# Shared experts of a two-layer Flamingo block as one stream of chunks, with the slot table's products in parts between them

## The diff under test

- `chunk` and `back` are functions of their own. Two back products of group 0 go into the last two attention bodies (i >= NB + 3). The others follow as one stream: after each chunk the back product of the chunk before it, also across the border of two groups. The last back product of the last early group stands in `routed`, behind the gate and up products of tile 0, and the one before it behind the first transposes.
- `ranks` follows chunk (1, 0) and writes bank 1 instead of 2.
- `table` is cut into parts of eight products, two parts in layer 0 and four in layer 1, placed in group 2 after chunk (2, 0) and on, in banks that alternate (`table_bank`); DVE adds the parts up in SBUF (`found_part`, `m.found`), and `slots` reads that.
- The gather transposes of tiles 0 and 1 go to bank 2. DVE's `results` of the last early group moves into routed body 0, in an order (`read_order`) that frees banks 5 and 4 early.
- ACT's `gates` comes after its first copy of group 1 instead of ahead of the group; DVE waits for POOL's iotas three operations later.

Of the old `table`, `shared` and `group`, which stand above with their line numbers, the lines taken out are not repeated.

```diff
+def read_order(l):
+    return (1, 2, 0, 3) if l.n == 0 else (1, 0, 2, 3)
+def table_bank(part):
+    c = (part + 1) // 2
+    return (c + 1) % 2 + (0 if part % 2 else 2)
...
+                        if g == 1 and c == 0:
+                            gates(l)
...
-                        nc.scalar.copy(m.gT[:, u % 2], ps[:, 4, 0:KD * P].rearrange("p (k t) -> p k t", k=KD)
+                        nc.scalar.copy(m.gT[:, u % 2], ps[:, 2 if i < 2 else 4, 0:KD * P].rearrange("p (k t) -> p k t", k=KD)
...
+                    if i >= NB + 3:
+                        back(l, 0, i - NB - 3)
...
+            def table(l, part):
                 m = B[l.n]
+                cols, n = (2 - l.n) * l.tiles, 2 * l.FC + (part + 1) // 2
+                if part == 0:
+                    pe.wait_ge(m.tab_ready.sem, m.tab_ready.at(1))
+                if part % 2:
+                    pe.wait_ge(m.silu_ready.sem, m.silu_ready.at(n))
+                else:
+                    pe.wait_ge(m.mid_ready.sem, m.mid_ready.at(n))
+                first = part * NB // 2
+                for j in range(first, first + NB // 2):
+                    ins = mm(ps[:, table_bank(part), 0:cols], m.ohc[0:T, j], m.tab[0:T, j], start=(j == first),
+                             stop=(j == first + NB // 2 - 1))
                 ins.then_inc(m.tab_done.sem, 1)
+            def back(l, g, c):
                 a, m = A[l.n], B[l.n]
+                if c == 0 and g == 0:
                     pe.wait_ge(a.crossT_ready.sem, a.crossT_ready.at(NB))
                     pe.wait_ge(a.final_read.sem, a.final_read.at(NB))
                     pe.wait_ge(m.back_in.sem, m.back_in.at(16 * (DMAS[l.n] - 2)))
+                if c == 0 and g:
+                    pe.wait_ge(m.shared_read.sem, m.shared_read.at(GT * g))
+                pe.wait_ge(m.mid_ready.sem, m.mid_ready.at(g * l.FC + c + 1))
+                r = l.rows(c)
+                for j in range(GT):
+                    ins = mm(ps[0:T, 4 + j, 0:D], m.midT_s[0:r, c, j * T:(j + 1) * T], m.ws_back[0:r, c],
+                             start=(c == 0), stop=(c == l.FC - 1))
+                if c == l.FC - 1:
+                    ins.then_inc(m.shared_done.sem, 1)
+            def chunk(l, g, c):
+                m = B[l.n]
+                n = g * l.FC + c
+                r = l.rows(c)
+                if l.half(c):
+                    pe.wait_ge(m.silu_ready.sem, m.silu_ready.at(n - 1))
+                    pe.wait_ge(m.mid_ready.sem, m.mid_ready.at(n - 1))
+                    both(l, g, c, c % 2)
+                    return
+                for half, bank, free, done in ((0, c % 2, m.silu_ready, m.gate_done),
+                                               (1, 2 + c % 2, m.mid_ready, m.up_done)):
+                    pe.wait_ge(free.sem, free.at(n - 1))
+                    if c == 1 and l.half(l.FC - 1):
+                        pe.wait_ge(m.mid_ready.sem, m.mid_ready.at(n - 1))
+                    if g == 1 and c == 0:
+                        pe.wait_ge(m.silu_ready.sem, m.silu_ready.at(n))
+                        pe.wait_ge(m.up_copied.sem, m.up_copied.at(n))
+                    if g == 1 and c == 1:
+                        pe.wait_ge(m.ranks_read.sem, m.ranks_read.at(2))
+                    part = 2 * c - 3 if half == 0 else 2 * c - 2
+                    if g == 2 and 0 <= part < 2 * l.K:
+                        pe.wait_ge(m.tab_read.sem, m.tab_read.at(part + 1))
+                    pe.nop(nofuse=True)
+                    for k in range(KD):
+                        ins = mm(ps[0:r, bank, 0:GN], m.ws_gu[:, half, k, c * P:c * P + r],
+                                 xnT[:, k, bass.ds(g * GN, GN)], start=(k == 0), stop=(k == KD - 1))
+                    ins.then_inc(done.sem, 1)
+            def shared(l):
+                a, m = A[l.n], B[l.n]
+                for c in range(2, l.FC - 1):
+                    back(l, 0, c)
+                pe.wait_ge(a.logits_ready.sem, a.logits_ready.at(NB))
+                pe.wait_ge(a.xnT_ready.sem, a.xnT_ready.at(NB))
+                last = (0, l.FC - 1)
+                for g in range(1, l.early):
                     for c in range(l.FC):
+                        chunk(l, g, c)
+                        if (g, c) == (1, 0):
                             ranks(l)
+                        if (g, c) == (l.early - 1, l.FC - 1):
+                            return
+                        if g == 2 and 0 <= 2 * c - 1 < 2 * l.K:
+                            table(l, 2 * c - 1)
+                        back(l, *last)
+                        if g == 2 and 2 * c < 2 * l.K:
+                            table(l, 2 * c)
+                        last = (g, c)
...
+                        bank = 2 if i < 2 else 4
+                            ins = nc.tensor.transpose(ps[:, bank, k * P:(k + 1) * P], m.g[u][:, k * P:(k + 1) * P], ident)
+                    if i == 1:
+                        pe.wait_ge(m.shared_read.sem, m.shared_read.at(GT * g + 1 + read_order(l).index(0)))
+                                    else:
+                                        last_free = (m.silu_ready, m.mid_ready)[half]
+                                        pe.wait_ge(last_free.sem, last_free.at(l.early * l.FC))
+                                        pe.wait_ge(m.gT_ready.sem, m.gT_ready.at(1 + half))
+                                if i == 0 and h == 1:
+                                    pe.wait_ge(m.mid_ready.sem, m.mid_ready.at(l.early * l.FC))
+                    if i == 0:
+                        back(l, g, l.FC - 1)
+                        if i == 1:
+                            pe.wait_ge(m.shared_read.sem, m.shared_read.at(GT * l.early))
+                            if i == 0 and c % C1 == 0:
+                                j = read_order(l).index(1 + c // C1)
+                                pe.wait_ge(m.shared_read.sem, m.shared_read.at(GT * g + 1 + j))
...
+                pe.wait_ge(m.mid_ready.sem, m.mid_ready.at(l.early * l.FC - 1))
                 turn(0, 0)
+                back(l, g, l.FC - 2)
+                pe.wait_ge(m.weights_in.sem, m.weights_in.at(16 * DMAS[l.n] * (E - 1 + l.n)))
+                if l.n == 0:
+                    pe.wait_ge(m.late_in.sem, m.late_in.at(16 * DMAS[0]))
                 run_tiles(pe, l, body, 0)
...
-                for j in range(GT):
+                for j in (read_order(l) if g == l.early - 1 else range(GT)):
...
+            def found_part(l, part):
+                m = B[l.n]
+                found = ps[:, table_bank(part), 0:(2 - l.n) * l.tiles]
+                dve.wait_ge(m.tab_done.sem, m.tab_done.at(part + 1))
+                if part == 0:
+                    v_.tensor_copy(m.found, found).then_inc(m.tab_read.sem, 1)
+                else:
+                    dve.wait_ge(m.tab_read.sem, m.tab_read.at(part))
+                    dve.nop(nofuse=True)
+                    v_.tensor_tensor(m.found, m.found, found, ALU.add).then_inc(m.tab_read.sem, 1)
...
+                for g in range(2, l.early):
                     for c in range(l.FC):
+                        middle(g, c)
                         if c == 0:
+                            results(l, g - 1)
+                        for part in (2 * c - 1, 2 * c):
+                            if g == 2 and 0 <= part < 2 * l.K:
+                                found_part(l, part)
+                                if part == 2 * l.K - 1:
+                                    slots(l)
...
+                    if i == 0:
+                        results(l, l.early - 1)
```

147 lines of the change are left out of this document (45 added, 102 removed).

## The computation

```python
x = x + tanh(g_xattn[l]) * cross_attention_l(layernorm(x), ctx)
xn = layernorm(x)
logits = xn @ router                      # 8 experts; layer 0: top 1, layer 1: top 2
routed = sum over the chosen experts e of gate_e * (silu(xn @ w1[e]) * (xn @ w3[e])) @ w2[e]
shared = (silu(xn @ ws1) * (xn @ ws3)) @ ws2
x = x + tanh(g_ffn[l]) * (routed + shared)
```

## The kernel as it stood

| | us |
|---|---|
| median of 3 runs | 901.02 |
| fastest and slowest run | 899.88, 901.75 |
| the profiled execution's own time | 905.39 |
| its span, first to last instruction | 903.5 |
| TensorE busy | 849.7 (94%) |
| DVE, ACT, POOL busy | 376.5, 292.5, 176.4 |

### Its profile

The page is one execution under the profiler, slowest core; times in us unless marked ns, Lnnn a source line. Parts: engine busy times, 40 slices in busy tenths (PEclk is TensorE's granted clock), DMA queues, the critical chain, the costliest instruction groups (busy, mean ns, idle before and its releaser), DMA issues.

```text
span 903.5 us, 12816 instructions
## 1 busy us (share of the span) xinstructions
PE 849.7 (94%) x3892; PEld 601.9 (67%) x3892; DVE 376.5 (42%) x1361; ACT 292.5 (32%) x693; POOL 176.4 (20%) x202
## 2 busy tenths in 40 slices
PE   6999999999989999999959999999989999999995
PEld 5787786666656766776647888765746666666653
DVE  3689988441211222222246666558111111111117
ACT  2577774320112222122115455531012222222220
POOL 4011101121001222122020100012103333333321
PEclk9999999997998999999979999989799999999998
DMA  7266569003000011012055474400001111111126
GB/s 209 70 195 185 170 204 340 12 0 120 1 34 19 24 36 35 25 36 81 12 144 195 155 240 136 144 21 1 24 6 47 43 45 47 43 47 47 42 62 205
DMA packets 49707, 79.12 MB, mean 88 GB/s; under 512 B 6279, under 2 KB 32397, under 8 KB 49645
## 3 DMA queue, kind: packets, MB, share of 16 engines
q1 hardware_dynamic: 25936, 37.91, 13.9%
q10 hardware_dynamic: 17804, 24.91, 8.3%
q0 software_dynamic: 5904, 15.50, 5.8%
HBM read 65.43 MB, written 12.87 MB: 87 GB/s over the span
## 4 chain that ended last, share of the span: by engine, by line
PE 74%; DVE 3%; issue 2%; ACT 1%; DMA 1%; POOL 0%; SPq 0%; DVEq 0%; ACTq 0%; POOLq 0%
PE ps L1189 25%; PE ps L1204 13%; PE ps L1138 8%; PE ps L1108 7%; PE ps L1212 4%; PE ps L941 2%; PE ps L993 2%; PE ps L1020 2%; PE ps L1083 2%; PE ps L1026 2%; PE ps L1173 1%; PE ps L1059 1%; PE ps L984 1%; DMA work<-returned 1%; PE ps L971 1%
## 5 line engine op out<-in xcount | busy, mean ns | idle before, releaser
L1189 PE MATMUL ps<-expert_weights,work 128*128 x616 | 233.5, 528 | 0.8 <-issue 0.7
L1189 PEld LDWEIGHTS ps<-expert_weights,work 128*128 128x128 f32 x616 | 114.6, 193 | 85.5 <-issue 55.0
L1204 PE MATMUL ps<-expert_weights,work 128*128 x532 | 128.2, 383 | 1.6 <-ACT work L844 1.6
L1204 PEld LDWEIGHTS ps<-expert_weights,work 128*128 128x128 f32 x532 | 99.1, 190 | 39.3 <-issue 25.3
L1823 POOL DMA_INDIRECT returned<-work,ints x56 | 55.4, 989 | 281.2 <-PE ps L1173 228.8
L844 ACT COPY work<-ps 128x512 f32<-128x512 f32 x56 | 32.8, 586 | 212.0 <-PE ps L1212 212.0
L1683 DVE TENSOR_TENSOR work<-work,ps 128x512 f32<-128x512 f32 x35 | 24.1, 688 | 134.8 <-PE ps L1189 134.8
L1770 POOL TENSOR_TENSOR x_stream<-x_stream,layer_constants 112x256 f32<-112x256 f32 x32 | 25.0, 781 | 187.7 <-DVE expert_weights L1362 175.2
L1680 DVE SCALAR_TENSOR_TENSOR work<-ps,work 128x352 f32<-128x352 f32 x42 | 24.5, 584 | 88.4 <-ACT work L837 66.9
L1814 POOL DMA_INDIRECT work<-xn_rows,ints x41 | 40.0, 975 | 105.9 <-PE ps L1173 72.6
L1668 DVE COPY work<-ps 128x256 f32<-128x256 f32 x56 | 23.8, 425 | 82.1 <-PE ps L1204 82.1
(11 more groups left out here) (299 smaller groups left out, 1294.0 us busy)
## 6 DMA issues: line engine op xcount, KB each, us to landing
expert_weights<-in_L_ffn_W_dram ACTq DMA_DIRECT2D x24, 512.0 KB, 4.8
work<-in_ctx_dram SPq DMA_DIRECT2D x32, 336.0 KB
expert_weights<-in_L_ffn_w_eDF_dram ACTq DMA_DIRECT2D x8, 704.0 KB, 5.0
expert_weights<-in_L_ffn_w_eDF_dram SPq DMA_DIRECT2D x8, 704.0 KB, 8.8
xn_rows<-expert_weights ACTq DMA_DIRECT2D x32, 112.0 KB, 2.9
work<-returned SPq DMA_DIRECT2D x16, 224.0 KB, 3.3
expert_weights<-mask_rows SPq DMA_DIRECT2D x16, 164.1 KB, 3.6
expert_weights<-in_L_ffn_w_eFD_dram ACTq DMA_DIRECT2D x4, 640.0 KB, 6.9
```

The costliest lines, as they stand in the source:

```text
L1189: ins = mm(ps[:, 2 * half + h, 0:l.FH], m.gT[:, u % 2, k], w.rearrange("p a f -> p (a f)"), start=(k == 0), stop=(k == KD - 1))
L1204: ins = mm(ps[:, 7, 0:D], m.midT[0:r, c], w, start=(c == 0), stop=(c == l.FC - 1))
```

## On the chip

New time over old: 0.969, so faster.

The changed kernel took **874.1 us** (median of 4 runs, 870.8 to 874.5) against 901.4 for the kernel before on the same chip (4 runs): a ratio of 0.969, 95% interval 0.967 to 0.972. The forecast was 875.7, in a range of 870 to 886. Further runs of the changed kernel gave 872.4, with a ratio of 0.968 (0.964 to 0.973).

A forecast was written before the change was run, and what follows sets the result against it. TensorE bounds the kernel, 74% of the chain that ended last. Of 31.8 us to be had, less waits of 1.1, 1.0 and 1.65 and one fall of 2.7, 25.3 remained: 901.0 - 25.3 = 875.7 us, range 870 to 886.

The forecast's parts named there:

- What could be had: TensorE's idle time plus low-clock loss, last attention bodies to second routed tile: 14.1 us in layer 0, 17.7 in layer 1.
- Step 1: Back products 0 and 1 of group 0 in attention bodies 19 and 20 fill idle 2.1 and 2.4, avoid low clock 2.6.
- Step 2: Back products one chunk behind: POOL waits (2.9) and gaps before tile 0 (2.8, 2.7) go; new transpose wait 0.55 per layer.
- Step 3: Ranks after chunk (1,0), table in group 2: layer 1 waits 1.0 before ranks, 1.65 before part 0; layer 0 none.
- Step 4: Table parts between wide products: low clock at table and following chunks (3.15 + 2.0, 2.4 + 2.7) goes, less one fall.
- One fall: One drop of TensorE's clock where idle time or a 64-row product meets a narrow table part, priced 2.7 (1.7 to 5.1).
- Step 5: Layer 1's gather lands 0.4 ahead of its use, so its wait is priced at nothing; 2 us if cover were gone.
- signs of being wrong: Clock 0.5 at several parts, first gather transpose waiting for its DMA, or PE waiting for DVE's additions between parts.
- Step 6: ACT's gates after its copy of chunk (1,0), two table loads and a sigmoid moved out of idle time: costs nothing.
- New costs: Tile 0 transpose waits 1.1, layer 1 waits before ranks 1.0 and before part 0 1.65, one clock fall 2.7.
- the rule that spoke against the change: Idle gaps between bursts lower the clock: narrow parts would not matter, the wait before part 0 would; gain 22.9.
- second rival: Layer 1's 1.65 idle plus part 0 cost the clock in full, 5.1 as the old table did: 878.1; chance 0.17.

The follow-up runs named there:

- old_tail: Changed kernel with the last two back products ahead of the first gather transposes again and DVE's results read ahead of tile 0: 883.8 us.
- one_table: Changed kernel with each layer's table products in one run again, after the last back product of group 1: 882.3 us.
- wide_table: Changed kernel with each layer's table in one run, most products 128 columns wide instead of 42 or 35: 870.8 us.
- idle_only: Changed kernel with split comparison and shortened DVE chain; layer 1's part 0 moved ahead of group 1's last back product, next chunk waiting for DVE: 872.8 us.

## Review

### Why the prediction was right, step by step

- **What could be had.** 31.8 us of idle time and low clock were named. The regions got 26.4 shorter and hold new costs of 7.0 (below), so 33.5 went. The two sides agree within about 5%.
- **Step 1**, back products into the bodies: right in place, and near in size (2.1 + 2.4 + 2.6 - 1.0 = 6.1 by its terms). Without them the tail's idle time, the low clock behind it and a later start of the ranks come back, 5.8 us. The remark that a later dispatch costs in exchange holds too: it is the 1.06 at the ranks.
- **Step 2**, the stream: right. The waits on POOL are gone, the tail is worth 5.5 in layer 0 (2.8 + 2.7 + 0.65 - 0.55 = 5.6 by its terms) and 2.8 in layer 1, or 4.5 with the fall at part 0 that old_tail happened not to have (4.85). The new wait before tile 0's transposes is 0.67 each instead of 0.55: the read was priced rightly (0.39 for one more bank), its start too low. Missed were the waits at tile 1's gates, 0.44 and 0.31, behind those transposes.
- **Step 3**, DVE's chain in layer 1: 1.06 before the ranks (1.0) and 1.75 before part 0 (1.65). That the chain from the ranks on fixes the table's start was the right picture, as the constant 23.4 us shows.
- **Step 4**, the clock: the rule drawn from 630.4 to 639.7, that the run of narrow products lowers it, is shown by one_table (falls without idle time) and wide_table (same run, wider, no fall). One fall was counted and one came, at part 0 of layer 1, for idle time and a narrow part together. Its price of 2.7 was too high: 4.78 - 3.09 = 1.7, the lower bound.
- **Step 5**, the gather: priced at nothing with a margin of 0.4, it waited 0.44. The step that failed is its start: POOL issued it 1.77 us after the last part (623.13 to 624.90), not 1.2 + 0.3, and from issue to the transposes it took 3.6 (to 628.54), where 2.8 is the median over all gathers:

```profile
624.90 1.06 POOL L1884 DMA_INDIRECT work<-xn_rows,ints  x1 [24.06 <-DVEq L1695]
...
628.54 0.41 PE L1206 MATMUL ps<-fixed,work 128*128 128x128 f32 x2 [0.44 <-DMA work<-xn_rows,ints]
```

  A wait of the first gather transpose for its DMA was one of the signs of being wrong that the prediction named. It came true, with these 0.44 us.
- **Step 6**, ACT's gates: nothing, as said; no wait for them stands in TensorE's list.

New costs: forecast 1.1 + 1.0 + 1.65 + 2.7 = 6.45; measured 1.34 + 1.06 + 1.75 + 1.69 + 0.44 + 0.75 = 7.0. That these sums are so near is in part luck: the fall was priced 1.0 too high, which hid most of the 1.2 of waits that were missed (the gather and tile 1's gates). What went was 1.7 more than named; so 26.4 for 25.3, and the time came out 1.6 lower than forecast.

On the rule that spoke against the change: in the profile and the runs, the clock fell within uninterrupted work (layer 0 of one_table: 4.32 busy of 4.32 at 0.83, 0.54 behind it), stayed at 1.00 behind 2.43 us of idle time (idle_only), and fell at the waits before tile 0 (old_tail: 2.7 idle, then 0.68). The Trainium skill, "TensorE: Matmul & The Clock Gate", section "Why this matters for your kernels", names idle gaps between bursts as the cause of drops within a kernel. Its row is on longer gaps than these, so the second finding does not contradict it, and the second rival, which put the 1.65 us before part 0 under that rule, was the prediction's own reading. The third finding is a drop beside idle time as the page has it, though over shorter gaps; the first is a case that it doesn't cover, and there the measurement decides.
